# A gated residual layer in split fp32: another order of the last pair's closing, of the head's band, and of ScalarE's first instructions

## What was changed

Four things. In the last pair the order of the units is another one: both last plain units stand ahead of product 7, the row tiles 0 and 1 get their sums, convolution and gate ahead of product 4, product 4 is done for row tile 2 and then for row tile 3, and the closing scalings are divided between ScalarE and VectorE with ten stores from the SyncE queue (the last 32 rows of tile 1 wait for the second convolution). GpSimd makes a low part of x in two halves. The band's steps stand between the first transposes of weights and of x in place of one block behind them, and the first low part of x stands ahead of the first transposed weights. ScalarE runs a small copy, with it the load of its table, ahead of its later DMA issues, and its first rounding of x ahead of three later loads.

```diff
+ORDER_LAST = [("C", 0, 0), ("C", 0, 1), ("C", 0, 2), ("C", 0, 3), ("P", 2, 0), ("P", 2, 1),
+              ("P", 1, 0), ("P", 1, 1), ("P", 5, 0), ("P", 5, 1), ("C", 1, 0), ("P", 6, 0), ("P", 6, 1),
+              ("C", 1, 1), ("C", 1, 2), ("P", 3, 0), ("P", 3, 1), ("C", 1, 3), ("P", 7, 0), ("P", 7, 1),
+              ("P", 4, 0), ("P", 4, 1)]
...
# SyncE, the end
+            scalings = PAIRS * ST * (B - 1)
+            for i, (p, t, end) in enumerate(((0, 0, P), (0, 1, EDGE), (1, 0, P), (1, 1, EDGE))):
+                sp.wait_ge(scaled, scalings + i + 1)
+                store_last(p, t, 0, end)
+            for i, (t, first) in enumerate(((2, 0), (3, 0), (1, EDGE))):
+                sp.wait_ge(scaled, scalings + 4 + i + 1)
+                store_last(0, t, first, P)
+                sp.wait_ge(scaled_dve, i + 1)
+                store_last(1, t, first, P)
...
# VectorE, the band: the same steps, in parts
-            def prepare_band():
+            def prepare_band(steps):
...
+                for j in steps:
+                    if j == 0:
...
# VectorE, the last pair's end
+            def finish_last(first):
+                n = N - 1
+                masked_sums(B - 1, range(2), first, "e12")
+                row_means(B - 1, slice(0, 2), row_sums(B - 1) - 2)
+                add_cl22(n)
+                add_s3(n)
+
+                add(n, "b21", BETA, 1, 0, "cl21")
+                for t, name in ((2, "g21a"), (3, "g21b")):
+                    dve.wait_ge(unit_used, used(n, ("P", 4, t - 2)))
+                    dve.wait_ge(acc_read, reads(n, "b21"))
+                    part_of = x1[:, t, chunk_cols(n, 0)]
+                    nc.vector.tensor_tensor(part_of, psum[:, GAMMA, t - 2, :], part_of, ALU.add).then_inc(acc_read, 1)
+                    masked_sums(B - 1, [t], first, name)
+
+                dve.wait_ge(conv_ready, B)
+                row_means(B - 1, slice(2, ST), row_sums(B - 1))
+                dve.wait_ge(gate_ready, B + 1)
+                for t, start in ((2, 0), (3, 0), (1, EDGE)):
+                    part_of = x1[start:, t, PAIR_COLS:2 * PAIR_COLS]
+                    nc.vector.tensor_scalar(part_of, part_of, late1[start:, t:t + 1], None, ALU.mult).then_inc(scaled_dve, 1)
...
# VectorE, the head
-            for u in range(2):
-                turn(("x first", u), staged[:, 2 * u:2 * u + 2, :])
-                turn(("w first", u), wcl[:, 2 * u:2 * u + 2, :])
-                lo_plain_x(0, u)
+            turn(("x first", 0), staged[:, 0:2, :])
+            lo_plain_x(0, 0)
+            turn(("w first", 0), wcl[:, 0:2, :])
+            prepare_band(range(2))
+            turn(("x first", 1), staged[:, 2:4, :])
+            turn(("w first", 1), wcl[:, 2:4, :])
+            lo_plain_x(0, 1)
...
             for z in range(ZS):
                 turn_block_x(0, z)
+                prepare_band(range(2, TAPS)[z:z + 1])
             make_s1(0)
             make_s32(0)
             make_s4(0)
             turn_blocks(0, 0)
-            prepare_band()
             turn_blocks(0, 1)
...
             add_e1(0)
+            make_t3(0, 0)
             add_e12a()
-            make_t3(0, 0)
             make_t3(0, 1)
...
# ScalarE, the head
+            act.wait_ge(iota_ready, 2)
+            nc.scalar.copy(gate[:, 0:1], column[:, 0:1])
             act.wait_ge(ids_loaded, 16)
             adapter = act.value_load(ids[0:1, 0:1], min_val=0, max_val=ADAPTERS - 1)
             load_head(("w first", 0), first_w(0, adapter))
             load_head(("x first", 1), first_x(1))
+            round_plain_x(0, 0)
             load_head(("w first", 1), first_w(1, adapter))
             for h in range(2):
                 load_head(("x next", h), next_x(h))
-            round_plain_x(0, 0)
+            round_w(0, ("C", 0, 0))
             load_head(("w next", 0), next_w(0, adapter))
-            round_w(0, ("C", 0, 0))
             load_head(("w next", 1), next_w(1, adapter))
...
# ScalarE, the end (close scales one tile's rows)
-            row_sum(N - 1, 0, 1, "b21")
-            open_gate(B - 1)
-            for p in range(PAIRS):
-                for h in (1, 0):
-                    for t in range(2 * h, 2 * h + 2):
-                        scale(p, t)
-                    store(B - 1, p, h)
...
+            open_gate(gate, gate1, slice(0, 2))
+            close(0, 0, 0, P, gate1)
+            close(0, 1, 0, EDGE, gate1)
+            close(1, 0, 0, P, gate1)
+            row_sum(N - 1, 0, (2,), "g21a")
+            row_sum(N - 1, 0, (3,), "g21b")
+            close(1, 1, 0, EDGE, gate1)
+            open_gate(late, late1, slice(1, ST))
+            close(0, 2, 0, P, late1)
+            close(0, 3, 0, P, late1)
+            close(0, 1, EDGE, P, late1)
...
# GpSimd
-                nc.gpsimd.tensor_tensor(area(lo), area32(source), area(hi).bitcast(F32),
-                                        ALU.subtract).then_inc(x_lo_pool, 1)
+                for k in range(2):
+                    half = slice(k * ROWS, (k + 1) * ROWS)
+                    last = nc.gpsimd.tensor_tensor(area(lo)[:, half], area32(source)[:, half],
+                                                   area(hi)[:, half].bitcast(F32), ALU.subtract)
+                last.then_inc(x_lo_pool, 1)
...
# TensorE, the end
+            u = chunk_unit(N - 1, 1, 2)
+            plain(N - 1, u, (2, 3, 0, 1), lambda t: False, False).then_inc(unit_used, 1)
+            product(N - 1, 3, EPS, False)
+            u = chunk_unit(N - 1, 1, 3)
+            plain(N - 1, u, (0, 1, 2, 3), lambda t: False, True).then_inc(unit_used, 1)
+            pe.wait_ge(acc_read, reads(N - 1, "s2"))
+            product(N - 1, 7, BETA, False)
+
+            pe.wait_ge(mean_ready, B)
+            pe.wait_ge(acc_read, reads(N - 1, "e12"))
+            convolve(0, 2)
+            last_product(N - 1)
+            pe.wait_ge(gate_read, B)
+            pe.wait_ge(mean_ready, B + 1)
+            convolve(1, ST)
```

More of the change, by code:

```diff
@@ L38 @@
 ORDER_FIRST = [("C", c, u) for c in range(2) for u in range(4)] + [("P", r, v) for r in (2, 1, 5, 6, 3, 7, 4) for v in range(2)]
+ORDER_LAST = [("C", 0, 0), ("C", 0, 1), ("C", 0, 2), ("C", 0, 3), ("P", 2, 0), ("P", 2, 1),
+              ("P", 1, 0), ("P", 1, 1), ("P", 5, 0), ("P", 5, 1), ("C", 1, 0), ("P", 6, 0), ("P", 6, 1),
+              ("C", 1, 1), ("C", 1, 2), ("P", 3, 0), ("P", 3, 1), ("C", 1, 3), ("P", 7, 0), ("P", 7, 1),
+              ("P", 4, 0), ("P", 4, 1)]
 UNITS = len(ORDER)
-UNIT = {u: i for i, u in enumerate(ORDER)}
-UNIT_FIRST = {u: i for i, u in enumerate(ORDER_FIRST)}
 RING = 3
@@ L49 @@
 READS = ["cl21", "s1", "e1", "g11", "s2", "s3", "e12", "cl22", "b21"]
+READS_LAST = ["cl21", "s1", "e1", "g11", "s2", "e12", "cl22", "s3", "b21", "g21a", "g21b"]
 READS_FIRST = ["cl22", "g11", "s1", "cl21", "e1", "e12a", "s2", "e12", "s3", "b21"]
@@ L115, in turns, with order @@
         return PIECE[name] + 1
+    def order(n):
+        return ORDER_FIRST if n == 0 else ORDER_LAST if n == N - 1 else ORDER
     def unit(n, u):
-        return UNITS * n + UNIT[u] if n > 0 else UNIT_FIRST[u]
+        return UNITS * n + order(n).index(u)
     def used(n, u):
@@ L126, in pool_los @@
     def pool_los(n, u):
-        order = ORDER if n > 0 else ORDER_FIRST
-        before = sum(v not in ON_DVE for v in order[:order.index(u) + 1])
+        before = sum(v not in ON_DVE for v in order(n)[:order(n).index(u) + 1])
         return (UNITS - len(ON_DVE)) * n + before
@@ L133, in reads @@
             return READS_FIRST.index(name) + 1
-        return len(READS_FIRST) + len(READS) * (n - 1) + READS.index(name) + 1
+        return len(READS_FIRST) + len(READS) * (n - 1) + (READS_LAST if n == N - 1 else READS).index(name) + 1
     def x_his(b, what):
@@ L194, in lora_gate_program @@
         gate1 = sb("gate1", [P, ST])
+        late = sb("late", [P, ST])
+        late1 = sb("late1", [P, ST])
         psum = ctx.enter_context(nc.psum_tensor("psum", [P, 4, 2, ROWS], F32))
@@ L221, in lora_gate_program, with last_part @@
         scaled = sem("scaled")
+        scaled_dve = sem("scaled_dve")
+        last_stored = sem("last_stored")
         stored = [[sem(f"stored{p}{h}") for h in range(2)] for p in range(PAIRS)]
+        EDGE = P - BLK
+        out_last = out.rearrange("n (t p) (r j) -> n r t p j", p=P, r=PAIRS)
+        def last_part(p, t, first, end):
+            cols = slice(p * PAIR_COLS, (p + 1) * PAIR_COLS)
+            return out_last[bass.ds(B - 1, 1), p, t, first:end].rearrange("n p j -> (n p) j"), x1[first:end, t, cols]
         block = ctx.enter_context(nc.Block())
@@ L338, in _, with store_last @@
                     load_residual(b, 1)
+            def store_last(p, t, first, end):
+                to, part_of = last_part(p, t, first, end)
+                sp.dma_start(to, part_of).then_inc(last_stored, 16)
+            scalings = PAIRS * ST * (B - 1)
[7 more added lines that the diff above has]
+                store_last(1, t, first, P)
             for p in range(PAIRS):
```

(147 more changed lines are left out.)

## The computation

```python
# x: (8, 512, 2048) f32, weight: (16, 2048, 2048) f32, conv_w: (1, 1, 5)
w = weight[adapter_ids]
x = x + jnp.einsum('bsi,boi->bso', x, w)
mask = (jnp.arange(2048)[None, :] < length[:, None]).astype(x.dtype)
y = jnp.einsum('bet,bt->be', x, mask) / length[:, None]
yc = conv1d(y, conv_w, padding=2)          # along the 512 rows
x = x + x * sigmoid(yc)[:, :, None]
```

## Baseline

| what | before |
|---|---|
| median of the runs | 1384.08 us |
| the profiled execution, its time / its span | 1385.03 / 1383.2 us |
| TensorE busy, whole span | 1327.4 us (96%) |
| VectorE / GpSimd / ScalarE busy | 1054.0 / 917.6 / 592.8 us |
| TensorE 20 to 40 us: busy, matmuls, granted clock | 20.00 us, 90, 1.00 |
| TensorE 60 to 80 us: busy, matmuls, granted clock | 13.73 us, 52, 0.83 |
| TensorE 80 to 110 us: busy, matmuls, granted clock | 24.93 us, 105, 1.00 |
| TensorE waiting for GpSimd's low parts, 110 us to the end | 11.4 us in 28 waits, longest 0.5 us |
| last addition of VectorE / first scaling / end | 1362.91 / 1368.41 / 1383.2 us |
| landing of a closing store of 1 MB | 4.1 us, median of four |

### Its profile

One profiled execution on the slowest core, in us unless ns is written; L12 is line 12 of the kernel. 1 busy time (PEld: TensorE's weight loads), 2 busy tenths in 40 slices (PEclk: granted clock), 3 DMA queues, 4 the chain that ended last, 5 costly groups with the idle time before them and its releaser, 6 DMA issues.

```text
span 1383.2 us, 18319 instructions
## 1 busy us (share of the span) xinstructions
PE 1327.4 (96%) x5808; PEld 1086.2 (79%) x5808; DVE 1054.0 (76%) x860; ACT 592.8 (43%) x714; POOL 917.6 (66%) x608
## 2 busy tenths in 40 slices
PE   5889999999999999999999999999999999999994
PEld 4767888788887888778887888878888788887883
DVE  6998989659886598866997669975889649896541
ACT  3333445434553335532455334543445434454333
POOL 4665686748768387584877758686586846877381
PEclk9999999999999999999999999999999999999997
DMA  9919578865778566694867929679288774778103
GB/s 235 243 41 256 134 179 235 212 140 124 182 213 213 123 159 193 197 217 87 204 181 215 208 67 221 185 212 210 66 184 237 196 175 101 173 230 215 44 0 122
DMA packets 210307, 236.15 MB, mean 171 GB/s; under 512 B 29986, under 2 KB 193826, under 8 KB 210210
## 3 DMA queue, kind: packets, MB, share of 16 engines
q1 hardware_dynamic: 193666, 198.26, 60.9%
q10 hardware_dynamic: 16544, 36.71, 7.2%
HBM read 201.33 MB, written 33.55 MB: 170 GB/s over the span
## 4 chain that ended last, share of the span: by engine, by line
PE 60%; POOL 13%; DVE 11%; ACT 6%; DMA 4%; issue 3%; ACTq 1%; SPq 0%; DVEq 0%; POOLq 0%
POOL ring_lo L934 13%; PE psum L1003 12%; PE psum L1012 12%; PE psum L1005 12%; PE psum L1047 9%; PE psum L1039 8%; PE psum L1041 8%; DVE wblk L475 3%; ACT x L788 3%; DVE xs L436 2%; DMA out<-x 2%; ACT ring_hi L714 2%; DVE ring_lo L470 2%; DVE x L503 1%; DMA x<-x 1%
## 5 line engine op out<-in xcount | busy, mean ns | idle before, releaser
L934 POOL TENSOR_TENSOR ring_lo<-wblk,ring_hi 128x512 fp32r<-128x512 f32 x328 | 508.2, 1576 | 171.7 <-ACT ring_hi L714 171.6
L934 POOL TENSOR_TENSOR ring_lo<-wcl,ring_hi 128x512 fp32r<-128x512 f32 x248 | 346.9, 1425 | 265.8 <-ACT ring_hi L714 265.8
L714 ACT CAST ring_hi<-wblk 128x1024 fp32r<-128x1024 f32 x228 | 238.9, 1054 | 436.0 <-PE psum L1012 208.3
L1003 PE MATMUL psum<-ring_hi,xc_hi 128*128 128x512 f32 x1024 | 400.1, 391 | 14.2 <-DVE xc_lo L429 14.2
L1005 PE MATMUL psum<-ring_hi,xc_lo 128*128 128x512 f32 x1024 | 399.2, 390 | 0.0
L1039 PE MATMUL psum<-ring_hi,xs 128*128 128x512 f32 x896 | 350.8, 392 | 7.9 <-DVE x L503 7.9
L1041 PE MATMUL psum<-ring_hi,xs 128*128 128x512 f32 x896 | 349.7, 390 | 0.0
L1047 PE MATMUL psum<-ring_lo,xs 128*128 128x512 f32 x896 | 243.8, 394 | 14.8 <-POOL ring_lo L934 14.7
L1012 PE MATMUL psum<-ring_lo,xc_hi 128*128 128x512 f32 x1024 | 255.3, 389 | 0.0
L503 DVE TENSOR_TENSOR x<-psum,x 128x1024 f32<-128x1024 f32 x145 | 173.5, 1214 | 101.9 <-PE psum L1047 55.5
L475 DVE TENSOR_TENSOR wblk<-wblk 128x1024 f32<-128x1024 f32 x128 | 204.5, 1611 | 41.7 <-POOL ring_lo L934 37.8
(11 more groups left out here) (44 smaller groups left out, 576.7 us busy)
## 6 DMA issues: line engine op xcount, KB each, us to landing
raw<-weight SPq DMA_DIRECT2D x1008, 128.0 KB, 3.9
x<-x SPq DMA_DIRECT2D x32, 1024.0 KB, 6.0
out<-x ACTq DMA_DIRECT2D x32, 1024.0 KB, 4.3
raw<-x SPq DMA_DIRECT2D x248, 128.0 KB, 4.1
raw<-weight ACTq DMA_DIRECT2D x16, 128.0 KB, 7.3
raw<-x ACTq DMA_DIRECT2D x8, 128.0 KB, 6.9
ids<-adapter_ids SPq DMA_DIRECT2D x1, 0.0 KB
len_i<-lengths ACTq DMA_DIRECT2D x1, 4.0 KB, 3.5
```

The lines of the kernel that those rows point to most:

```text
L714: nc.scalar.copy(ring_hi[:, g % RING, :], unit_source(n, u)).then_inc(hi_ready, 1)
L934: last = nc.gpsimd.tensor_tensor(ring_lo[:, g % RING, half], unit_source(n, u)[:, half], ring_hi[:, g % RING, half].bitcast(F32), ALU.subt ...
L1003: nc.tensor.matmul(acc, xc_hi[:, 2 * w + k, rows], hi, start=first(t) and k == 0, stop=False, skip_group_check=True)
```

## A guess before measuring

The prediction took TensorE to bound the kernel, with gains only where it idles at the start and behind its last product: 1384.1 - 10 - 8 = 1366 us, range 1360 to 1373.

## Measured

Run time went down by 1.3%.

The changed kernel takes 1366.25 us (median of four runs, 1365.32 to 1368.73) against 1384.13 us: ratio 0.9873, 95% interval 0.9856 to 0.9890, 17.9 us less. The profiled executions have spans of 1383.2 and 1363.5 us, 19.7 us apart, because the one before (1385.03 us) was among the slower of its runs and the one after (1365.32) the fastest. The medians judge a kernel; where in the span the time went is read from the traces.

The account below looks back on a forecast made before the run.

Parts of the forecast that it names:

- head: Start of the kernel, where TensorE idles: spreading the band steps and starting TensorE earlier was to gain 10 us.
- closing: End of the kernel, behind the last product: scaling and storing half the output under that product was to gain 8 us.
- halved low parts: GpSimd's low parts of x cut in two: forecast as nothing on the path, 0 us.
- TensorE's waits from 110 us on: From 110 us on: TensorE's waits taken as small, so only the kernel's start and end were to count.
- the stall: 60 to 80 us: removing TensorE's 6.3 us wait for VectorE's addition and the clock dip behind it, counted as 7 us.
- TensorE's earlier start: Start of the kernel: table loaded first and first rounding ahead of later loads, TensorE to start an estimated 2 us earlier.
- 1 for GpSimd: Start of the kernel: of TensorE's 3.3 us of waits for GpSimd, which may return in another place, 1 us counted gained.
- the 8 us of the forecast: Band of 11.6 us on VectorE: placed between transposes, delaying them 3 us, so VectorE reaches the addition about 8 us earlier.
- 11 us behind the last product: End of the kernel: half an addition, sums, gate (4 us), three scalings on two engines (3.4) and stores, an estimated 11.
- the small convolution: Ahead of the last product: one small convolution moved there, at 1.4 us.
- feared slowing of the band steps by GpSimd: Between the x transposes: loads, sums and low parts held back 8 us; with closing stores queued, 1388 us; chance slower 0.02.

## Afterwards

### Why the total was right and its parts were not

The forecast of 1366 us met 1366.25 by luck, as a sum of three terms each of which was off: head 10 us (measured 4.5 by undoing it, 5.5 in the trace), closing 8 (measured 4.9 by undoing it, 5.7 in the trace), halved low parts 0 (measured 8.8). Two terms too large by 8.6 us together covered one that was missing.

**Main cause.** The largest part of the gain comes from GpSimd's halved low parts of x, a part that the title of the change doesn't name and the forecast called "nothing on the path". With whole low parts and all else changed the kernel took 1375.06 us; with the halves alone in the old kernel, 1377.05 against 1384.41. They act through an order, not a length. In the first pair of each later batch entry VectorE's low part of x for product 6 and a GpSimd instruction start within 0.1 us of each other. Whoever comes second waits the first one out: 2.36 us in place of 1.22 for VectorE in the old kernel, 1.22 in the new. VectorE works its queue in order, and behind this low part stand two differences of weight blocks and an addition to `x1`. ScalarE waits for that addition, sums its rows and then rounds the next x and weights, from which GpSimd makes the low parts that TensorE waits for. In the kernel before, the chain of waits runs this way in pair 10 (start, us, what):

```profile
902.53 2.36 DVE xs L436
904.89 4.47 DVE wblk L475 x2
909.36 1.15 DVE x L503
...
912.01 1.89 ACT xs L726 x2
...
916.50 1.06 ACT ring_hi L714
...
917.62 9.47 POOL ring_lo L934 x6
```

So about 1.1 us of VectorE reach the end, seven times. This was shown by putting the low parts back whole and delaying GpSimd there by one memset of 0.09 us: 1367.39 us, and the one entry of seven in which VectorE still came second was the one without the gain.

**The step that failed for it.** The forecast put the halves at nothing because TensorE's waits from 110 us on were small (11.4 us in 28), and took small for fixed. But three of these waits, 1.4 us together, stand in the first pair of each later batch entry, where TensorE keeps pace with GpSimd; VectorE and GpSimd do lie on the path there. After the change the waits from 110 us on are 6.9 us in 20.

**Head, mechanism right, sum wrong.** The forecast said that the making of the band matrix, 11.6 us in one piece, holds up an addition on VectorE for which TensorE stands 6.3 us. It did: with the band spread out that wait is gone, and with it the low clock. From 60 to 80 us TensorE now does 77 matmuls at a granted clock of 1.00 (2.4 GHz), where it did 52 at 0.83. But the forecast added three gains, 7 us for the stall, 2 for TensorE's earlier start and 1 for GpSimd, that stand in one chain. TensorE's early start ends in new waits for VectorE (0.8, 1.0 and 0.3 us) and for GpSimd, and GpSimd's run of sixteen low parts starts when VectorE's subtractions allow it, at 74.81 us against 80.63, and takes 27.90 us against 27.83. So the head gives at most what VectorE's chain was moved by, 69.82 - 63.93 = 5.9 us, and the earlier start of 2.5 us adds nothing to it. That chain was also moved by less than the 8 us of the forecast, which let 3 of the 11.6 us of band come back: 4.1 came back because the transposes of x ended at 42.8 us against 38.7 (adding a tap to the band took 1.55 us where it took 0.57 with GpSimd idle), and 1.6 because the two low parts ahead of the addition took 3.87 us against 2.32, now beside GpSimd, which had been idle there before.

**Closing, mechanism right, size off.** The forecast left 11 us behind the last product: half an addition, sums and gate 4, three scalings on two engines 3.4, and 3.6 for stores. The first took 3.5 us and the scalings 3.4. The term that was mis-sized is the stores: 6.0 us from the last scaling to the end. The stores behind the gate, four of 512 KB and two of 128 KB, move 2.36 MB. The first was issued at 1355.29 us, and from 1357 to 1360 us, in which the last scaling ends (1357.47), the DMAs ran at 406 GB/s with all of them busy (share 1.02); at that rate 2.36 MB are 5.8 us. So these stores, not the scalings, end the kernel. The kernel before was no different: there the DMAs ran at 399 GB/s from 1372 to 1382 us. Ahead of the last product the small convolution cost 1.5 us, 0.7 of them waiting for the means, close to the 1.4 forecast.

**The range and the way to a slower time.** The range of 1360 to 1373 us held the time. The feared slowing of the band steps by GpSimd did come, 4.1 us where 8 were feared, but it was paid inside a head that still gained.

### What to carry to other kernels

Where two engines share something that only one can hold for a whole instruction, look in the trace for instructions that take one of two durations, and for starts that nearly coincide: who is first there can be worth as much as a redesign, here 1.1 us at each of seven entries, and it can be set on purpose with a delay of 0.1 us on the engine with slack. A gain from such a tie is fragile (with the delay, one entry of seven still went the other way), so measure each part of a change by itself before crediting it. Gains that stand in one chain of waits are not added: the head gave no more than its slowest link moved.

### What the hardware showed that was not expected

The recorded starts name the winner of a near tie down to about 0.01 us. In the eight traces a VectorE addition or subtraction of 1024 columns with both inputs in SBUF starts within 0.1 us of a GpSimd one 309 times, and in 301 of them the one recorded second is the one that took about 1 us longer. In four of the other eight the starts lie 0.01 us apart or less. The last four are from the run with a memset on VectorE ahead of its low part: recorded 0.08 us behind GpSimd's instruction, the low part was not held up, and why stays open. What moved the two by the 0.08 us that reversed the order after the halving was not found. And cutting a GpSimd instruction of 1024 columns in two made its total longer, 76.7 us against 64.6 for the same 24 low parts, and the kernel faster.
